# The edge sums of the second graph layer: windows that carry the overlap on in PSUM and are stored plainly, in place of windows added in DRAM

## What was changed

- TensorE sums quads into two PSUM banks in turn. After the last product of a quad it adds one more: a 128x128 matrix that shifts the sums of the quad before (`window_sum`) by the distance of the two window starts, so that a window holds finished sums for the rows it shares with the one before.
- The copy of a quad's bank is made by ScalarE in the third block of the next quad, and ScalarE stores it itself with a plain DMA (no accumulation). GpSimd issues gathers only.
- There are four one-hot buffers (two are those of layer 0's `dst_rows_sb`), so the one-hot of block b waits for the sums of block b-4.
- VectorE makes the shift matrix once a quad (one 128x128 comparison), and some small operations in the setup make the distances and check that they are not negative.
- The table of layer 1 is zeroed in the setup, before the sort, and no longer at the start of layer 0.

```diff
+        hot_four = [equal[j][:, :, :].bitcast(F32) for j in range(2)] + [dst_rows_sb[j][:, :, :].bitcast(F32) for j in range(2)]
+        carry_hot = parts_flat[0][:, 4 * WT:4 * WT + WIN]
+        carry_at = sb("carry_at", [P, NQ])
...
# GpSimd
-            def add_window(quad):
-
-                first = window_start(pool, 4 * quad)
-                pool.wait_ge(window_copied, quad + 1)
-                settle(pool)
-                if not (isinstance(quad, int) and quad == 0):
-                    pool.wait_ge(window_added, 16 * quad)
-                    settle(pool)
-                pool.dma_start(sums1[0][bass.ds(first, WIN), :], window_sum[:, :],
-                               accum_op=ALU.add).then_inc(window_added, 16)
-
             def edges1_windows(b, quad, m):
 
                 gather1_windows(b, quad, m)
-                if m == 2 and not first_four(b):
-                    add_window(quad - 1)
...
# ScalarE
             act.wait_ge(zeros_set, 1)
             zero_sums0(0, zeroed)
+            zero_sums1(0)
...
             with act.If(fit):
-                zero_sums1(1)
...
-                if m == 0 and not first_four(b):
-                    copy_window(quad - 1)
+                if m == 2 and not first_four(b):
+                    copy_window(quad - 1, 1 - odd)
+
+            def copy_window(quad, odd):
+
+                first = window_start(act, 4 * quad)
                 act.wait_ge(summed1_done, 4 * quad + 4)
                 wait(act, window_added, 16 * quad)
-                nc.scalar.activation(window_sum[:, :], ps_beta[0][0:WIN, 0:W1], ACT.Copy).then_inc(window_copied, 1)
+                nc.scalar.activation(window_sum[:, :], ps_beta[odd][0:WIN, 0:W1], ACT.Copy).then_inc(window_copied, 1)
+                act.wait_ge(window_copied, quad + 1)
+                settle(act)
+                act.dma_start(sums1[0][bass.ds(first, WIN), :], window_sum[:, :]).then_inc(window_added, 16)
...
# VectorE, setup
+            nc.vector.memset(carry_at[:, 0:1], 0.0).then_inc(carry_step, 1)
+            nc.vector.tensor_copy(carry_from[:, :], quad_firsts[:, 0:NQ - 1]).then_inc(carry_step, 1)
+            nc.vector.tensor_tensor(carry_at[:, 1:NQ], quad_firsts[:, 1:NQ], carry_from[:, :], ALU.subtract).then_inc(carry_step, 1)
...
# VectorE, layer 1
+            def match_carry(quad):
+
+                dve.wait_ge(summed1_done, 4 * quad)
+                nc.vector.tensor_scalar(carry_hot, columns[:, :], carry_at[:, bass.ds(quad, 1)], None,
+                                        ALU.is_equal).then_inc(carry_ready, 1)
+
             def edges1_windows(b, quad, m):
                 edge_gates(b, quad, m)
-                if not early(b):
-                    dve.wait_ge(summed1_done, b - 1)
-                nc.vector.tensor_tensor(hot[m % 2][:, :, :], columns[:, :].unsqueeze(1).broadcast_to([P, T, WIN]),
+                if m == 2 and not first_four(b):
+                    match_carry(quad)
+                if not first_four(b):
+                    dve.wait_ge(summed1_done, b - 3)
+                nc.vector.tensor_tensor(hot_four[m], columns[:, :].unsqueeze(1).broadcast_to([P, T, WIN]),
...
# TensorE
                 if m == 0:
-                    if first_four(b):
+                    if isinstance(quad, int) and quad < 2:
                         pe.wait_ge(beta_ready, 2 * NB)
                     else:
-                        pe.wait_ge(window_copied, quad)
+                        pe.wait_ge(window_copied, quad - 1)
+                carries = m == 3 and not first_four(b)
                 for t in range(T):
-                    last = nc.tensor.matmul(ps_beta[0][0:WIN, 0:W1], hot[m % 2][:, t, :].bitcast(F32), terms1_windows[m][:, t, :],
-                                            start=(m == 0 and t == 0), stop=(m == 3 and t == T - 1))
+                    last = nc.tensor.matmul(ps_beta[odd][0:WIN, 0:W1], hot_four[m][:, t, :], terms1_windows[m][:, t, :],
+                                            start=(m == 0 and t == 0), stop=(m == 3 and t == T - 1 and not carries))
+                if carries:
+                    pe.wait_ge(window_copied, quad)
+                    pe.wait_ge(carry_ready, quad)
+                    last = nc.tensor.matmul(ps_beta[odd][0:WIN, 0:W1], carry_hot, window_sum[:, :], start=False, stop=True)
                 last.then_inc(summed1_done, 1)
```

More of the change, by code:

```diff
@@ L201, in gnn @@
         src_windows = src_sb + gather_sb
-        hot = equal
+        hot_four = [equal[j][:, :, :].bitcast(F32) for j in range(2)] + [dst_rows_sb[j][:, :, :].bitcast(F32) for j in range(2)]
         window_sum = sb("window_sum", [WIN, W1])
+        carry_hot = parts_flat[0][:, 4 * WT:4 * WT + WIN]
+        carry_at = sb("carry_at", [P, NQ])
+        carry_from = beta_scaled[:, 0:NQ - 1]
         inverse = sb("inverse", [P, CH, H])
@@ L305, in gnn @@
         window_added = sem("window_added")
+        carry_ready = sem("carry_ready")
+        carry_step = sem("carry_step")
         sums1_landed = sem("sums1_landed")
@@ L359, in fours, with quads @@
                 body(NB - 4 + m, NB // 4 - 1, m)
+        def quads(eng, body):
+            for quad in range(3):
+                for m in range(4):
+                    body(4 * quad + m, quad, m, quad % 2)
+            with eng.Fori(1, (NQ - 3) // 2) as i:
+                for odd in (1, 0):
+                    for m in range(4):
+                        body(8 * i + 8 - 4 * odd + m, 2 * i + 2 - odd, m, odd)
+            for quad in range(NQ - 2, NQ):
+                for m in range(4):
+                    body(4 * quad + m, quad, m, quad % 2)
         def early(b):
@@ L791, in _ @@
                 fours(pool, edges1_windows)
-                add_window(NB // 4 - 1)
-                pool.wait_ge(window_added, 16 * (NB // 4))
-                pool.sem_inc(sums1_landed, 1)
             with pool.Else():
@@ L808, in _, with zero_sums1 @@
         def _(act):
[L810 to L814, removed]
+            def zero_sums1(t):
+                act.dma_start(sums1[t].rearrange("(p a) w -> p a w", p=P),
+                              zeros[:, 0:W1].unsqueeze(1).broadcast_to([P, ROWS // P, W1])).then_inc(zeroed1, 16)
             def zero_sums0(c, done):
@@ L993, in _ @@
             with act.Else():
-                zero_sums1(T)
+                for t in range(1, T):
+                    zero_sums1(t)
                 zero_sums0(1, zeroed_other)
@@ L1025, in edges1, with edges1_windows @@
                     copy_sum1(b - 1, 1 - j)
-            def edges1_windows(b, quad, m):
+            def edges1_windows(b, quad, m, odd):
                 act.wait_ge(dot_step, 4 * b + 4)
@@ L1031, in edges1_windows @@
                                      dots[:, :, :].rearrange("p a t -> p (a t)"), ACT.Sigmoid).then_inc(gates_ready, 1)
-                if m == 0 and not first_four(b):
-                    copy_window(quad - 1)
-            def copy_window(quad):
+                if m == 2 and not first_four(b):
+                    copy_window(quad - 1, 1 - odd)
+            def copy_window(quad, odd):
+                first = window_start(act, 4 * quad)
                 act.wait_ge(summed1_done, 4 * quad + 4)
                 wait(act, window_added, 16 * quad)
-                nc.scalar.activation(window_sum[:, :], ps_beta[0][0:WIN, 0:W1], ACT.Copy).then_inc(window_copied, 1)
+                nc.scalar.activation(window_sum[:, :], ps_beta[odd][0:WIN, 0:W1], ACT.Copy).then_inc(window_copied, 1)
+                act.wait_ge(window_copied, quad + 1)
+                settle(act)
+                act.dma_start(sums1[0][bass.ds(first, WIN), :], window_sum[:, :]).then_inc(window_added, 16)
             with act.If(fit):
-                fours(act, edges1_windows)
-                copy_window(NB // 4 - 1)
+                quads(act, edges1_windows)
+                copy_window(NQ - 1, (NQ - 1) % 2)
+                act.wait_ge(window_added, 16 * NQ)
+                act.sem_inc(sums1_landed, 1)
             with act.Else():
@@ L1272, in _ @@
                                     .broadcast_to([P, NB // 4, 4 * T]), ALU.subtract).then_inc(fits_step, 1)
+            quad_firsts = ps_sum[:, 0:NB].rearrange("p (w a) -> p w a", a=4)[:, :, 0]
+            nc.vector.memset(carry_at[:, 0:1], 0.0).then_inc(carry_step, 1)
+            nc.vector.tensor_copy(carry_from[:, :], quad_firsts[:, 0:NQ - 1]).then_inc(carry_step, 1)
+            dve.wait_ge(carry_step, 2)
+            nc.vector.tensor_tensor(carry_at[:, 1:NQ], quad_firsts[:, 1:NQ], carry_from[:, :], ALU.subtract).then_inc(carry_step, 1)
             dve.wait_ge(fits_step, 3)
@@ L1275, in _ @@
             nc.vector.tensor_reduce(out=reach[:, 2:3], in_=offset[:, :], axis=AX.X, op=ALU.min).then_inc(fits_step, 1)
+            dve.wait_ge(carry_step, 3)
+            nc.vector.tensor_reduce(out=reach[:, 7:8], in_=carry_at[:, :], axis=AX.X, op=ALU.min).then_inc(carry_step, 1)
+            dve.wait_ge(carry_step, 4)
```

(16 more changed lines are left out.)

## What the kernel has to compute

```python
pa = jax.nn.sigmoid(review_feat @ prob_w.T)
ra = jax.nn.sigmoid(review_feat @ review_score_w.T)
rf = review_feat @ review_w.T
h_src = weight[src_idx]
cj_e = cj[src_idx]
a = attn[:, None]
m = (h_src * pa + rf * (ra * a)) * cj_e
h = jax.ops.segment_sum(m, dst_idx, num_segments=ci.shape[0])
return h * ci
```

## The kernel as it stood

| what | value |
|---|---|
| time, median of 3 (range) | 6574.4 us (6569.84 to 6574.62) |
| the profiled execution's own time | 6568.62 us |
| its span in the profile | 6567.0 us |
| busy PE / DVE / ACT / POOL | 4307.9 / 4655.1 / 2579.6 / 3719.2 us |
| layer 1's gathers on POOL | start at 4099.3 us, last ones at about 6501 us |

### Profiler output for the unedited kernel

One profiled execution on the slowest core, in us unless ns is written; L12 is line 12 of the kernel. 1 busy time (PEld: TensorE's weight loads), 2 busy tenths in 40 slices (PEclk: granted clock), 3 DMA queues, 4 the chain that ended last, 5 costly groups with the idle time before them and its releaser, 6 DMA issues.

```text
span 6567.0 us, 118962 instructions
## 1 busy us (share of the span) xinstructions
PE 4307.9 (66%) x24510; PEld 2649.4 (40%) x24510; DVE 4655.1 (71%) x10029; ACT 2579.6 (39%) x6154; POOL 3719.2 (57%) x3799
## 2 busy tenths in 40 slices
PE   6115999999999999999999993333333333333334
PEld 5112555555555555555555551232322223233223
DVE  9885888888888888888888887455545455555554
ACT  5003666666766666676666662000000000000000
POOL 1002555555555555555555551767777767677774
PEclk9557999999999999999999996555555555555555
DMA  6402333333333333333333332222222222222222
GB/s 248 87 0 69 76 73 75 74 73 76 73 75 74 75 74 73 77 74 74 74 76 74 74 74 73 47 48 47 49 48 48 48 47 49 48 48 47 48 49 58
DMA packets 492576, 442.47 MB, mean 67 GB/s; under 512 B 276872, under 2 KB 373513, under 8 KB 491401
## 3 DMA queue, kind: packets, MB, share of 16 engines
q0 software_dynamic: 137360, 180.87, 17.1%
q1 hardware_dynamic: 335310, 246.22, 13.6%
q10 hardware_dynamic: 19856, 14.83, 1.3%
HBM read 363.86 MB, written 77.63 MB: 67 GB/s over the span
## 4 chain that ended last, share of the span: by engine, by line
PE 41%; issue 18%; DVE 14%; POOL 10%; another core or an unknown queue 7%; DMA 3%; ACT 3%; SPq 1%; POOLq 1%; DVEq 1%; ACTq 0%
PE ps_beta L1649 12%; PE ps_hidden L1597 9%; PE ps_hidden L1598 8%; DVE work L1313 6%; POOL ends L768 5%; POOL work L768 4%; PE ps_beta L1657 3%; PE ps_sum L1668 3%; DVE work L1201 2%; PE ps_alpha L1631 2%; PE ps_T L1586 1%; PE ps_alpha L1640 1%; DMA work<-src_table,src_sb 1%; DVE dots L1502 1%
## 5 line engine op out<-in xcount | busy, mean ns | idle before, releaser
L1820 PE MATMUL ps_beta<-work,equal 128*128 128x128 f32 x3232 | 818.6, 435 | 1693.2 <-DVE feat_gate L1518 608.3
L669 POOL DMA_INDIRECT ends<-split_table,src_sb x808 | 777.2, 962 | 1409.1 <-issue 1391.1
L1820 PEld LDWEIGHTS ps_beta<-work,equal 128*128 128x128 f32 x3232 | 711.4, 325 | 1801.0 <-issue 1661.6
L1597 PE MATMUL ps_hidden<-ends_parts,w_high 128*128 128x512 f32 x2424 | 1110.8, 458 | 138.4 <-ACT ends_hot L876 56.4
L1201 DVE TENSOR_TENSOR work<-work,ps_hidden 128x512 f32<-128x512 f32 x1616 | 1103.6, 683 | 53.3 <-ACT work L829 42.2
L829 ACT ACTIVATE work<-ps_hidden 128x512 f32<-128x512 f32 x1616 | 952.5, 601 | 204.3 <-PE ps_hidden L1598 166.2
L768 POOL DMA_INDIRECT work<-src_table,src_sb x808 | 812.2, 1005 | 385.3 <-issue 262.5
L669 POOL DMA_INDIRECT ends<-split_table,gather_sb x808 | 806.2, 998 | 389.3 <-issue 290.3
L768 POOL DMA_INDIRECT ends<-src_table,gather_sb x808 | 825.6, 1022 | 294.1 <-issue 242.2
L1598 PE MATMUL ps_hidden<-ends_hot,window 128*128 128x512 f32 x2424 | 959.6, 396 | 3.7 <-issue 3.7
L1206 DVE TENSOR_TENSOR beta<-beta_scaled,ps_beta 128x512 f32<-128x512 f32 x808 | 552.9, 684 | 413.8 <-ACT beta_scaled L881 365.1
(11 more groups left out here) (184 smaller groups left out, 6051.8 us busy)
## 6 DMA issues: line engine op xcount, KB each, us to landing
window<-window_table SPq DMA_DIRECT2D x808, 96.2 KB
dst_rows_sb<-by_src SPq DMA_DIRECT2D x404, 128.0 KB
ends<-in_edge_attr SPq DMA_DIRECT2D x202, 128.0 KB
key_rows<-in_edge_attr SPq DMA_DIRECT2D x202, 128.0 KB
window_table<-parts SPq DMA_DIRECT2D x49, 386.0 KB, 2.4
sums<-key_rows POOLq DMA_DIRECT2D x404, 32.6 KB
ends<-split_table,src_sb POOLq DMA_INDIRECT x808
ends<-split_table,gather_sb POOLq DMA_INDIRECT x808
```

What stands on the lines that cost most here:

```text
L669: pool.indirect_dma_start(out=ends[m][:, t, :], out_offset=None, in_=split_table, in_offset=bass.IndirectOffsetOnAxis(ap=src_windows[m][:, ...
L1597: nc.tensor.matmul(o, w1_high[:, k * P:(k + 1) * P], ends_parts[j][:, :], start=True, stop=False)
L1820: last = nc.tensor.matmul(ps_beta[0][0:WIN, 0:W1], hot[m % 2][:, t, :].bitcast(F32), terms1_windows[m][:, t, :], start=(m == 0 and t == 0) ...
```

## A guess before measuring

GpSimd's gather issue was taken to bound layer 1. Savings of 177 + 90 - 2 = 265 us, plus a few us at the tail, gave about 6305 us, 8 times in 10 between 6255 and 6400.

## On the chip

Change in run time: +0.39%.

| | before | changed |
|---|---|---|
| median (range) | 6571.03 us (6562.35 to 6580.6) | 6596.03 us (6584.56 to 6608.41) |
| ratio to before, 95% interval | | 1.0039 (1.0029 to 1.0049) |
| span of the profiled execution | 6567.0 us | 6591.4 us |
| first gather of layer 1 to its last | 4099.3 to 6501.1 us, 2,402 us | 4077.0 to 6523.0 us, 2,446 us |

The kernel became slower by 25 us where 265 us less were forecast. In the two profiled executions layer 1 begins 22 us earlier and takes 44 us longer.

What follows compares the result with a forecast made beforehand.

Steps and rivals of the forecast that it cites:

- What bounds the stage: Layer 1: GpSimd, issuing the gathers, is the bound, with 1,938 of 2,200 us for gathers and the gaps between them.
- The term of 177 us: Layer 1, GpSimd: removing the accumulating DMA and the idle time before it gives back 177 us over 101 quads.
- The term of 90 us for the ring's stalls: Layer 1: waits for free gather buffers behind the accumulation nearly vanish, worth 110 us over 101 quads, 90 counted.
- VectorE's slack: Layer 1: VectorE has time to spare; its long idle before the one-hot is a wait for the ring, no work.
- The strongest way to the other side: Layer 1: ScalarE's store and register load delay sigmoids, VectorE waits, 3 us stall a quad, near 6600 us; slower given 0.04.
- Zeros and setup: Setup: 3.3 MB of zero stores move there from layer 0's start, counted as nothing; small VectorE operations add some 2 us.

## Afterwards

### Why the prediction was wrong

**What bounds the stage.** The prediction said: GpSimd, at 1.31 us a gather, with the rest of the stage waiting for it, so that time taken off GpSimd comes back whole. The busy and idle times it added up were right, but the bound was not a fixed one. GpSimd runs ahead of SyncE (loads) and VectorE (terms), and these become slower the longer it issues gathers without a gap. After 25 us of unbroken gathers 99% of SyncE's instructions in the changed kernel are slow, 0.70 us each with 0.70 us between them, in place of 0.02 to 0.05 us. Then loads or terms are late, and GpSimd stands still: 53 times for 3 to 7 us, 270 us in the 2,200, against 11 times and 46 us before. The others catch up, and it begins anew.

**The term of 177 us, "should come back whole".** This is the step that failed. The prediction took the accumulating DMA for pure cost to GpSimd, 177 us over the layer, and gave its removal no price elsewhere. The DMA and its idle time, 162 us of the 2,200 us looked at, did vanish, but the idle time before the gathers rose from 543 to 731 us, by 188 us. Stretches of gathers without a break grew from 13.5 to 27.1 us in the mean, since the accumulating DMA had stood between them every 16 gathers, with 1.3 us or more free of gathers. The main cause of the measured outcome is that nothing breaks up the gathers for long enough any more. This was shown by putting a pause back: 1.5 us of clearing an unused buffer on GpSimd once a quad (2.3 us without a gather) took the changed kernel from a ratio of 1.0039 to 0.9924 of before, although it adds 138 us to GpSimd in the 2,200. A clearing of 0.34 us (1.2 us without a gather) took it only to 1.0008.

The longer pause gives GpSimd back nearly the work that the change had taken off it (138 us against 162), and GpSimd is then idle for 65 us above 0.30 us a gather where the kernel before had 100. So little more than that kernel's 0.8% on before could come of it, in place of the 4% forecast.

That the accumulating DMA had served as such a pause is argued from the kernel before, with its shorter stretches and no slow handoff of VectorE. The bare gap of 1.2 us did not put all of its effect back: the idle time before the gathers was still 731 us.

**The term of 90 us for the ring's stalls.** The prediction said that the accumulating DMA holds up the window's copy, the products and the one-hot until GpSimd runs out of free buffers, and that 90 us of this would go. VectorE's wait before the one-hot went from 574.8 to 3 us, so the mechanism of the old stall was read rightly. But GpSimd's waits above 0.30 us a gather did not shrink from 100 us: they grew to 731 - 0.30 x 1,450 = 296 us. Of its idle time 170 us ended with a load and 117 us with VectorE.

**VectorE's slack.** The prediction counted busy time alone. In the changed kernel 56 of 724 handoffs from one short VectorE operation to the next took over 0.3 us and up to 3.5 us, where the kernel before has none over 0.04. With the loads left out VectorE became what GpSimd waited for (257 us), and the kernel was only 1.1% faster than the changed one: no single slow engine is the cause, but the long stretches, which slow both SyncE and VectorE. With loads left out and the pause put in, the ratio fell further, from 0.9932 to 0.9866.

**Who issues the loads** decides which engine is slow, and not whether one is. When ScalarE issued them in the changed kernel, it had 788 instructions of 0.6 us or more, against 1 with SyncE as issuer, and the ratio was 1.0078.

**The strongest way to the other side** was named as ScalarE delaying the sigmoids, ending near 6600 us. The time came out there, 6596 us, by another mechanism, so the agreement is luck: ScalarE has one slow instruction in the 2,200 us, and the store seen in the timeline takes it 0.34 us to issue.

**Zeros and setup.** For moving the zeros ahead of the sort nothing was counted. Layer 1 began 22 us earlier; with the zeros written at the start of layer 0 again, layer 0's first gather came 8 us later, and the ratio of 1.0054 (1.0037 to 1.0071) cannot be told from the changed kernel's 1.0039 (1.0029 to 1.0049). So layer 1 itself lost 44 us, and the total 25.

The Trainium skill, "DMA: Bandwidth & Descriptors", section "SWDGE vs HWDGE vs iDMA", says that GpSimd writes its DMAs' descriptors to rings in SBUF by software, while those of SyncE's and ScalarE's DMAs come from dedicated hardware, so that these DMAs are immune to VectorE's interference with the rings. No run here tests that interference. What the traces show is another: SyncE's and ScalarE's loads come late because the instructions that issue them take 0.70 us each, on whichever of the two issues them.

What stays open: which part of the chip is shared. On SyncE the slowing grows over 5 to 15 us of gathers (10% slow in the first 5 us in the changed kernel, 43% at 5 to 10, 72% at 10 to 15) and is gone 3 us after them, and it touches VectorE, which issues no DMA, but not ScalarE as long as that issues one store a quad. The runs do not show whether descriptors, semaphores or something else pile up. One rival is not tested: every execution on record has a span and a clock taken from its own recorded trace, so none tells whether the recording of so many instructions and DMA packets takes part in the slowing.

### What to carry to other kernels

Before counting time taken off a gather-issuing GpSimd as gained, look at what the other sequencers do late in a long run of gathers: instructions of 0.70 us on SyncE or a VectorE operation that waits 1 us or more for its own last result are the sign. Whatever interrupts such a run, even a costly DMA, may be what keeps the loads coming. So try a pause of about 2 us every 16 gathers and measure it. "The engine waits for nobody" and "the engine is busiest" do not yet make it the bound when its own activity sets the pace of those that feed it.

### What the runs showed of the hardware

- Long rows of GpSimd's gathers slow the instructions of other engines. On SyncE a register instruction takes 0.02 to 0.05 us when GpSimd is quiet, and 0.70 us with 0.70 us of nothing before it late in a stretch. In the changed kernel 10% are slow in the first 5 us of a stretch, 72% at 10 to 15 us, 99% from 25 us on, and 1% from 3 us after its end on.
- It moves with the work: ScalarE had 788 instructions of 0.6 us or more when it issued the loads, and 1 when it did not. VectorE's handoff of 0.03 us reached 3.5 us, and 43 of the 56 slow ones came 23 to 36 us into a stretch.
- More work on the busiest engine made the kernel faster: 138 us of clearing on GpSimd, a ratio of 0.9924 in place of 1.0039.
